# Waits of TensorE: separate semaphore instructions, or carried by the matmuls

### What is the reference?

```python
h = tok(x)                         # depthwise conv, stride 2, norm over the sample, PReLU
h = h + attn(layernorm(h))         # linear attention: ((x W) x^T) x
h = h + pk_ffn(layernorm(h))       # product keys: per head the top 16 of 64 x 64 keys, softmax,
                                   # weighted sum of rows of a key and a value table,
                                   # then causal attention over 8 heads, and Wo
h = h + linear_attn(layernorm(h))  # softmax over k, (k^T q), Wout, norm
h = h + moe(layernorm(h))          # top 2 of 8 experts, gelu; weighted sum
```

### Which lines change?

Everywhere in PE's block but at one place, `hold(pe, s, value)` becomes `pe.wait_ge(s, value)`. The wait at L1563 (`xn_ready`) stays a hold. Waits of other engines, the order of all work, the buffers and the values waited for are the same. The diff has 44 such lines; its core:

```diff
@@ prepare: fill, and the map of a head
                 use = bank_use(pair, "map", 3 * d + part)
                 if positive(use):
-                    hold(pe, bank_free, use)
+                    pe.wait_ge(bank_free, use)
...
                 if p == 0:
                     fill(0)
-                hold(pe, ranks_ready, 2 * DENSE * pair.n + 2 * d + p + 1)
+                pe.wait_ge(ranks_ready, 2 * DENSE * pair.n + 2 * d + p + 1)
@@ ranks, exponents
             if k == 0:
-                hold(pe, bank_free, bank_use(pair, "map", 3 * d + 2) + 1)
+                pe.wait_ge(bank_free, bank_use(pair, "map", 3 * d + 2) + 1)
...
             if positive(TWOS * pair.n + last_user + 1):
-                hold(pe, weights_ready, TWOS * pair.n + last_user + 1)
+                pe.wait_ge(weights_ready, TWOS * pair.n + last_user + 1)
...
-            hold(pe, penalty_ready, TWOS * pair.n + u + 1)
+            pe.wait_ge(penalty_ready, TWOS * pair.n + u + 1)
@@ product, cross
             if i == 0:
-                hold(pe, tab_loaded[u % TAB_RING], 16 * (QUADS // TAB_RING) * pair.n + 16 * (u // TAB_RING) + 16)
+                pe.wait_ge(tab_loaded[u % TAB_RING], 16 * (QUADS // TAB_RING) * pair.n + 16 * (u // TAB_RING) + 16)
             if i % 2 == 0:
-                hold(pe, weights_ready, TWOS * pair.n + c // 2 + 1)
+                pe.wait_ge(weights_ready, TWOS * pair.n + c // 2 + 1)
             if k == 0 and positive(DENSE * pair.n + d):
-                hold(pe, dense_out_ready, DENSE * pair.n + d)
+                pe.wait_ge(dense_out_ready, DENSE * pair.n + d)
...
-            hold(pe, dense_out_ready, DENSE * pair.n + d + 1)
-            hold(pe, bank_free, bank_use(pair, "dense", d))
+            pe.wait_ge(dense_out_ready, DENSE * pair.n + d + 1)
+            pe.wait_ge(bank_free, bank_use(pair, "dense", d))
@@ back, front and select: one or more at each step, as
-            hold(pe, l1_a_ready, count)
-            hold(pe, values_ready, count)
+            pe.wait_ge(l1_a_ready, count)
+            pe.wait_ge(values_ready, count)
```

More of the change, by code:

```diff
@@ L1317, in front @@
             yield FRONT["xin_tr"]
-            hold(pe, x_loaded[pair.par], 16 * pair.half + 16)
+            pe.wait_ge(x_loaded[pair.par], 16 * pair.half + 16)
             if positive(4 * done):
-                hold(pe, sim_ready, 4 * done)
+                pe.wait_ge(sim_ready, 4 * done)
             for p in range(2):
@@ L1324, in front @@
             yield FRONT["conv"]
-            hold(pe, x2t_ready, count)
+            pe.wait_ge(x2t_ready, count)
             for p in range(2):
@@ L1358, in select @@
                 if u == 0:
-                    hold(pe, xh2_t_ready, count)
+                    pe.wait_ge(xh2_t_ready, count)
                 else:
-                    hold(pe, sim_ready, 4 * done + u)
+                    pe.wait_ge(sim_ready, 4 * done + u)
                 M(p_f[:, :], xh2_t[pair.par][lanes(p), :], score_w[lanes(p), 512 * s:512 * s + 512],
@@ L1382, in prepare @@
             if d == 0:
-                hold(pe, pieces_ready, pair.n + 1)
+                pe.wait_ge(pieces_ready, pair.n + 1)
             fill(1)
@@ L1478, in back @@
             yield EARLY["queries"]
-            hold(pe, y_taken, done + 1)
+            pe.wait_ge(y_taken, done + 1)
             for hp in range(4):
@@ L1485, in back @@
             yield BACK["k_tr"]
-            hold(pe, bank_free, bank_use(pair, "dense", DENSE - 1) + 1)
-            hold(pe, summed, 2 * GATHERED * count)
-            hold(pe, q_ready, count)
+            pe.wait_ge(bank_free, bank_use(pair, "dense", DENSE - 1) + 1)
+            pe.wait_ge(summed, 2 * GATHERED * count)
+            pe.wait_ge(q_ready, count)
             if positive(done):
-                hold(pe, out_ready, done)
+                pe.wait_ge(out_ready, done)
             for p in range(2):
@@ L1498, in back @@
                 if p == 0:
-                    hold(pe, k_ready, count)
+                    pe.wait_ge(k_ready, count)
                 else:
-                    hold(pe, attn_o_ready, 2 * done + 1)
+                    pe.wait_ge(attn_o_ready, 2 * done + 1)
                 for a in range(2):
@@ L1510, in back @@
                 yield BACK[f"p_tr{p}"]
-                hold(pe, prob_ready, 2 * done + p + 1)
+                pe.wait_ge(prob_ready, 2 * done + p + 1)
                 for a in range(2):
@@ L1516, in back @@
                 yield BACK[f"pv{p}"]
-                hold(pe, prob_t_ready, 2 * done + p + 1)
+                pe.wait_ge(prob_t_ready, 2 * done + p + 1)
                 for a in range(2):
@@ L1524, in back @@
             yield BACK["o_tr"]
-            hold(pe, attn_o_ready, 2 * done + 2)
+            pe.wait_ge(attn_o_ready, 2 * done + 2)
             for p in range(2):
@@ L1530, in back @@
             yield BACK["wo"]
-            hold(pe, attn_o_t_ready, count)
+            pe.wait_ge(attn_o_t_ready, count)
             for p in range(2):
@@ L1537, in back @@
             yield BACK["xh3_tr"]
-            hold(pe, xh3_ready, count)
+            pe.wait_ge(xh3_ready, count)
             TR(px[:, 1, 0:128], xh3[:, :, :].rearrange("t p c -> t (p c)"), ident[:, :]).then_inc(xh3_tr, 1)
             yield BACK["qkv"]
-            hold(pe, xh3_t_ready, count)
+            pe.wait_ge(xh3_t_ready, count)
             M(px[:, 0, 0:128], xh3_t[:, :], wqkv_sb[:, 0, :], start=True, stop=True)
@@ L1567, in back @@
             yield BACK["logit"]
-            hold(pe, xn_t_ready, count)
+            pe.wait_ge(xn_t_ready, count)
             for p in range(2):
@@ L1572, in back @@
             yield BACK["hid"]
-            hold(pe, gap_ready, count)
+            pe.wait_ge(gap_ready, count)
             for q in range(4):
                 if q >= 2:
-                    hold(pe, hid_ready, 4 * done + q - 1)
+                    pe.wait_ge(hid_ready, 4 * done + q - 1)
                 for i in range(2):
@@ L1581, in back @@
             yield BACK["y"]
-            hold(pe, hid_ready, 4 * count)
+            pe.wait_ge(hid_ready, 4 * count)
             for p in range(2):
```

18 lines of the change are left out of this document (9 added, 9 removed).

### What does the profiler show before the change?

How to read it: one execution, slowest core, us unless ns; L and a number is a source line. 1 busy time by engine, 2 the same in 40 slices (tenths; PEclk the granted TensorE clock), 3 DMA queues, 4 the chain that set the end, 5 groups by cost and what they waited for, 6 DMA issues and landing times.

```text
span 11343.0 us, 281179 instructions
## 1 busy us (share of the span) xinstructions
PE 10198.0 (90%) x72608; PEld 8003.0 (71%) x72608; DVE 8728.9 (77%) x41793; ACT 7603.9 (67%) x17491; POOL 6186.2 (55%) x6186
## 2 busy tenths in 40 slices
PE   5998989989999899999998999999999989989998
PEld 4777767777777677777777777777777777777776
DVE  7877778778777787787777877777778778777783
ACT  4666666666666666666666666666666666666665
POOL 5555555555555555555555555555555555555553
PEclk9999999999999999999999999999999999999998
DMA  2333333333333333333333333333333333333332
GB/s 77 100 99 98 100 97 100 100 97 101 99 99 101 97 101 98 99 100 98 99 99 99 100 98 99 99 99 98 99 100 99 99 99 99 99 99 98 99 99 69
DMA packets 603820, 1108.58 MB, mean 98 GB/s; under 512 B 158672, under 2 KB 175568, under 8 KB 602192
## 3 DMA queue, kind: packets, MB, share of 16 engines
q1 hardware_dynamic: 405328, 686.35, 19.0%
q0 software_dynamic: 196608, 403.05, 14.2%
q10 hardware_dynamic: 288, 0.27, 0.0%
HBM read 1084.90 MB, written 4.19 MB: 96 GB/s over the span
## 4 chain that ended last, share of the span: by engine, by line
PE 54%; DVE 19%; ACT 15%; issue 7%; DVEq 4%; ACTq 1%; POOL 0%; DMA 0%; POOLq 0%
PE p_d L1436 20%; PE p_s L1414 6%; PE p_g L1378 5%; PE p_s L1423 5%; ACT ew L1174 4%; ACT p_s L1169 3%; DVE gath L943 3%; PE p_f L1362 2%; ACT prob L1242 2%; PE p_x L1585 2%; PE p_x L1521 2%; PE p_x L1578 2%; DVE rank_hot L915 1%; PE p_x L1507 1%; PE p_x L1514 1%
## 5 line engine op out<-in xcount | busy, mean ns | idle before, releaser
L654 POOL DMA_INDIRECT gath<-in_table,idx x6144 | 6161.9, 1003 | 5033.8 <-PE p_d L1436 3894.5
L1436 PE MATMUL p_d<-ew,tab 128*128 128x256 f32 x20480 | 5715.2, 390 | 11.5 <-ACT dense_t_sb L1180 4.2
L1169 ACT ACTIVATE p_s<-p_s 128x512 f32<-128x512 f32 x5120 | 3053.4, 596 | 2677.1 <-PE p_s L1414 2638.4
L1436 PEld LDWEIGHTS p_d<-ew,tab 128*128 128x128 f32 x20480 | 3411.4, 193 | 377.3 <-issue 46.5
L1174 ACT ACTIVATE ew<-p_s 128x512 f32<-128x512 f32 x5120 | 3077.0, 601 | 151.1 <-PE p_s L1423 149.6
L1423 PE MATMUL p_s<-mov,piece_sel 128*128 128x256 f16 x10240 | 1966.1, 274 | 284.8 <-ACT p_s L1169 275.0
L1414 PE MATMUL p_s<-mov,rank_sel 128*128 128x256 f16 x10240 | 1972.7, 275 | 47.2 <-issue 38.2
L1414 PEld LDWEIGHTS p_s<-mov,rank_sel 128*128 128x128 f16 x10240 | 966.1, 100 | 830.7 <-issue 279.4
L943 DVE SCALAR_TENSOR_TENSOR gath<-gath,kv_w 128x128 f32<-128x128 f32 x4608 | 1310.4, 346 | 64.2
L1423 PEld LDWEIGHTS p_s<-mov,piece_sel 128*128 128x128 f16 x10240 | 956.8, 98 | 533.2 <-issue 397.9
L915 DVE TENSOR_TENSOR rank_hot<-iota_k,rank_key 128x2048 f16<-128x2048 f16 x640 | 777.2, 1223 | 84.7 <-issue 72.1
(11 more groups left out here) (238 smaller groups left out, 12024.7 us busy)
## 6 DMA issues: line engine op xcount, KB each, us to landing
tab<-in_dense_t SPq DMA_DIRECT2D x2560, 256.0 KB
gath<-in_table,idx POOLq DMA_INDIRECT x6144
xin<-in_x SPq DMA_DIRECT2D x64, 128.0 KB, 2.2
out<-h_out SPq DMA_DIRECT2D x64, 64.0 KB
row_consts<-in_rows SPq DMA_DIRECT2D x1, 548.0 KB, 4.5
w_sb<-in_w SPq DMA_DIRECT2D x1, 512.0 KB, 6.2
w_sb<-in_w ACTq DMA_DIRECT2D x1, 256.0 KB, 4.8
gath<-in_wqpk_t SPq DMA_DIRECT2D x1, 256.0 KB, 5.7
```

The lines of the kernel that those rows point to most:

```text
L654: G.indirect_dma_start(out=gath[:, slot, k, :], out_offset=None, in_=table[:, :], in_offset=bass.IndirectOffsetOnAxis(ap=idx[pair.par][:, ...
L1169: A.activation(bank[:, :], bank[:, :], ACT.Relu, scale=-STEEP).then_inc(penalty_ready, 1)
L1436: M(p_d[:, 0:2 * T], tab[:, u % TAB_RING, i, :], ew[:, c % EW_RING, :], start=(k == 0), stop=(k == CHUNKS - 1)).then_inc(product_done, 1)
```

### What were the times without the change?

| what | us |
|---|---|
| median of 3 runs | 11342.55 (11342.33 to 11344.62) |
| the profiled execution, its own time | 11344.7 |
| its span, first to last instruction | 11343.0 |
| mean granted TensorE clock | 0.980 |

### What was expected?

PE was taken to set the pace in most of the span, DVE and ACT in stretches. Terms 45 + 14 + 20 + 6 = 85 us off 11342.55 gave 11258 us, range 11175 to 11345.

### Faster or slower?

Run time went down by 1.0%.

The changed kernel takes 11224.27 us (median of 4 runs, 11215.06 to 11233.49) beside 11342.44 us for the kernel before on the same chip (4 runs, 11336.63 to 11344.62): a ratio of 0.9897, 95% interval 0.9879 to 0.9914, 118 us less. The prediction was 11258 us in a range of 11175 to 11345. The profiled execution took 11233.49 us, its span 11231.7 us, the mean granted clock 0.977 (before 0.980).

The account below looks back on a forecast made before the run.

Parts of the forecast that it names:

- Single late waits: 743 late waits of PE, each alone ahead of its instruction: 75 ns less each, 56 us, of which 45 taken.
- Two waits, the first late: At L1378, 63 waits on L1188 lose 0.23 us each, 14 us; at L1554 counted 0, bound 15.
- Two waits, the second late: At L1443, L1388 and L1414 the later wait in the code is the late one and keeps its event: 0.
- Lags: Weight loads of L1436 and L1493 idle behind a wait because the sequencer comes late: 20 of 70 us gained.
- "issue" before L1436: Sign: PE's idle time before L1436's weight load that the profile charges to nothing, 46.5 us, would be gone.
- The branch: PE's loop branch leaves it dry for 38.2 us before L1414; a fuller queue might hide some: 6 us.
- the queue: PE's instruction queue, fuller once its sequencer waits no longer; rival: always full, hiding branch and lags, 11170 and below, 4%.
- Satisfied waits: Waits that already hold cost PE nothing as events and nothing on a weight load: 0, upper bound 25 ns each.
- the slower rival: Weight loads with waits can't start under the matmul before: about 25 ns at each of 19,070, 11735 us; 9%.

Follow-up runs that it names:

- e6_penalty: Against the kernel before, only the wait for the penalty (L1421, on the load of L1423) is carried: 11317.3 us, ratio 0.9973.
- e7_z_event: Against the changed kernel, the waits ahead of L1554 and L1559 are put back as separate events: 11217.65 us, ratio 0.9890.
- e12_rounds_all: Against the changed kernel, the loop is rolled out to 12 periods a round in place of 4: 11183.62 us, ratio 0.9856.
- e3_more_carried: Against the changed kernel, 15,360 more carried waits on the already reached consts_loaded, in ranks, exponents and products: 11227.55 us, ratio 0.9894.
- e8_rounds: Against e1_dense, the loop is rolled out to 12 periods a round in place of 4: 11215.1 us, ratio 0.9883.
- e11_late_last: Against e8_rounds, the two waits before L1378 in the other order, ranks_ready first and bank_free last: 11214.23 us, ratio 0.9880.
- e10_order: Against the changed kernel, the two waits before L1443 in the other order, bank_free first and dense_out_ready last: 11225.63 us, ratio 0.9893.
- e1_dense: Against the changed kernel, only the dense part's waits (L1370 to L1441) stay carried; front, scores and back keep separate events: 11204.96 us, ratio 0.9873.

### Why was the prediction right, and where not?

*Single late waits: 743 x 75 ns = 56, taken 45.* The steps of these lines fell by 45.8 us, but that it comes so near is luck: the size and the share were both off. DVE's 0.035 us was taken for PE, whose load comes 51 ns after the producer (63 less than 114); its first matmul, which is what counts, gains 90 ns at most of these lines (145 to 55). 743 of these are 67 us, so two thirds show in the steps, not the four fifths that I took. The count was too small as well: 697 loads of L1423 come 0.11 us after L1169, and the table of waits lists 315 of them. e6_penalty shows the handoffs of L1423 alone: 27 us.

*Two waits, the first late: 14, and 0 for L1554.* L1378 gave 14.6 us, but not in the way that I forecast: its handoff was 0.36 us and not L1554's 0.27, and it fell to 0.12 us and not to 0.04, since a register instruction carries the late wait. That the difference came out as forecast is luck. L1554 fell by 10.4 and the first pass of L1559 grew by 7.0, so the 15 us did mostly go to the wait for L1001, as said; e7_z_event gives the same exchange in the other direction.

*Two waits, the second late: 0.* This step failed. It rested on one pair of waits at the start, and took the earlier of two to be carried everywhere. Inside the loop register instructions stand between the waits and the load carries the later one: L1443 went to 0.05 us (-16.3 us), L1388 -5.3, L1414 some 4 beside the branch. The third wait of L1436 behind L1378, for L1180, belongs here too: 16.6 us in 189 steps, which I had taken for no wait at all. That is 42 us that were not in the sum. Mostly for the same reason 3,095 events are left and not 4,300. The trace of before could have told both: it shows which waits have a value that is worked out ahead of them.

*Lags: 20 of 70.* This term was mis-sized: L1436 behind L1341 fell by 16.4 us, L1436 with two waits by 7.4 and L1493 by 12.0, together 36. They are inside the bounds of 0 and 50. The step that I expected to vanish, "issue" before L1436, is still there 66 times (23.9 us), nearly always behind L1578, once in a pair; behind L1341 it is gone.

*The branch: 6, bounds 0 and 38.* It gave 8 (38.2 to 30.4 us). That a freer sequencer would cover it is refuted; the queue of which the prediction speaks here and among the rivals was my guess, and no trace shows one. Ten branches fewer give 21 us at the place itself (e12_rounds_all).

*Satisfied waits: 0.* Right, by e3_more_carried. In the slower rival the weight load loses its cover; it doesn't. The 5,120 loads of L1423 that follow the wait for L1169 start 0.107 us ahead of their own matmuls in the median, before the change and after it, and in 92% of them the matmul before, of 128 rows like the load, is still running by its modelled duration, in both kernels.

*What was missing.* Between the two profiled executions the low clock, +30 us at L1559, and some 30 us of growth spread over thousands of other steps. In all, what was too small or not in the sum (42 at the second late waits, 16 at the lags, 10 at L1554, 14 at L1482, L1550 and L1565, 2 at the branch) came to 84 us, and these two took 60 back. So the 85 of the sum and the 111 of the two profiled executions are closer together than the steps behind them: the late handoff as the main cause was right, and part of the nearness is luck.

### What carries over to other kernels?

Here a late wait paid for its form (a median of 114 ns from the producer to the weight load with an event, 51 ns carried, at L1423), and a carried wait that holds cost nothing that shows (15,360 more of them in e3_more_carried: 11227.55 us beside 11224.27): put waits on the instructions that need them, and if there are two, see that the one that comes late is the one carried by the load (at L1378 that took the median handoff from 123 to 51 ns, e8_rounds and e11_late_last; a register instruction between the two decided which it is, as in the 60 slow handoffs of L1443 in e10_order). To size such a change, count the late handoffs by the producer's end and the start of the weight load, and also the places where several waits stand in a row behind a stall; the table of waits misses many of both (it lists 315 of the 697 late loads of L1423 in the kernel before), because the modelled duration of the matmul before covers the idle time. And judge parts with care when the clock moves, and by more than one execution: here two parts worth 139 and 38 us alone made 118 together, and the same longer loop brought 41 us on one kernel and nothing that shows on another.

### What did the runs show of the hardware that I had not expected?

- On PE a separate event between the arrival and the weight load makes 114 ns of 51, and 145 of 55 up to the first matmul (L1423, medians of 315); a second one behind the late wait makes 267 (L1554), with a register instruction between the two 360 (L1378). A wait carried by a register instruction ahead of the load gives 123 ns (L1443 in e10_order, L1378 in e8_rounds), no better than an event.
- 15,360 separate waits that hold made the kernel 36 us longer, at a mean granted clock of 0.973 to 0.976 beside 0.978 to 0.979, though the sequencer is busy for 51 ns with each; as many carried ones cost nothing that shows (e3_more_carried).
- The lower clock level comes and goes at one place of the program, by one execution of each kernel: L1559 starts 130 us of it before, 259 after, 157 in e1_dense and 198 in e12_rounds_all, with dry stretches of 2.1 to 2.2 us ahead of it each time (129 to 136 us in 63 passes). What decides it stays open.
